# An audio tower kernel: loads, banks and step order of the opening, and the order of the last token steps

## The diff under test

In the opening: C_real and C_imag are loaded on the sync queue ahead of W_out, B_real, B_imag and theta stay on the ScalarE queue, and theta has a semaphore of its own. Each group of transposes of W_out has a PSUM bank of its own (the four banks of M among them), so the wait for VectorE's subtraction is gone; the subtractions go in the order LOW_WO, the groups in M's banks early, and the scalings of W_in are set between them. The first pass runs M's first three blocks row by row, the fourth after them. The products of sine and cosine are made by POOL instead of VectorE; ScalarE evaluates one sine early. The small shifts and comparisons move from the first token step to ahead of it, the b1 matmul into the third pass, the normalising of tile 1 ahead of the copies of M. In the last token steps: ScalarE copies xn ahead of the exponential and adds hx ahead of the token numbers; VectorE makes the weights ahead of the slots in step 12 and the maximum behind the statistics in the later ones; POOL makes the shift ahead of rs + 1 (in all steps) and moves the token numbers last. VectorE's subtractions for the first expert wait for the first gather.

```diff
-        p_woT = [p_logits, p_tok, bank[0], bank[1]]
         p_m = [p_attn, p_xfT, p_xnT, p_table]
+        p_woT = [z for pair in zip((p_logits, p_tok, bank[0], bank[1]), p_m) for z in pair]
...
+        LOW_WO = [1, 3, 0, 5, 7, 2, 4, 6]
...
+            for tile, source in ((s_cr, C_real), (s_ci, C_imag)):
+                sp.dma_start(tile, state_rows(source)).then_inc(state_loaded, 16)
             for m in range(KD):
                 sp.dma_start(w_out_sb[:, m, :], W_out[m * P:(m + 1) * P, :]).then_inc(w_out_loaded[m], 16)
...
+                    pool.tensor_scalar(minus_mean[0:R, :], mean[0:R, :], rs[0:R, :], -1.0, ALU.mult, ALU.mult).then_inc(done, 1)
                     if one_more is not None:
                         links(pool.tensor_scalar(one_more[0:R, :], rs[0:R, :], 1.0, None, ALU.add))
-                    pool.tensor_scalar(minus_mean[0:R, :], mean[0:R, :], rs[0:R, :], -1.0, ALU.mult, ALU.mult).then_inc(done, 1)
...
-                move_numbers(s + -4)
+                if not draining(s):
+                    move_numbers(s + -4)
...
+                if draining(s):
+                    move_numbers(s + -4)
...
+            pool.wait_ge(sincos_ready, 1)
+            pool.tensor_scalar(s_t1, s_sin, 0.0, None, ALU.mult).then_inc(made, 1)
+            chain(pool.tensor_scalar(s_cos, s_cos, 0.0, None, ALU.mult), 22)
+            pool.tensor_tensor(s_t2, s_cos, s_t1, ALU.subtract).then_inc(made, 1)
+            chain(pool.tensor_tensor(s_sin, s_cos, s_t1, ALU.add), 24)
+            pool.tensor_tensor(s_t2, s_t2, s_cr, ALU.mult).then_inc(made, 1)
+            chain(pool.tensor_tensor(s_sin, s_sin, s_ci, ALU.mult), 26)
+            pool.tensor_tensor(s_t2, s_t2, s_sin, ALU.subtract).then_inc(rest_made, 1)
...
                 norm_h(s + -1)
+                copy_T(s + -1, xn_transposed, p_xnT, xnT, attn_done, xnT_copied)
                 exp(s + -3)
+                add_hx(s + -1)
                 number_tokens(s + -4)
-                copy_T(s + -1, xn_transposed, p_xnT, xnT, attn_done, xnT_copied)
-                add_hx(s + -1)
...
-            for tile, source in ((s_br, B_real), (s_bi, B_imag), (s_cr, C_real), (s_ci, C_imag), (theta, A_theta)):
+            for tile, source in ((s_br, B_real), (s_bi, B_imag)):
+                act_e.dma_start(tile, state_rows(source)).then_inc(state_loaded, 16)
+            act_e.dma_start(theta, state_rows(A_theta)).then_inc(theta_loaded, 16)
...
+            act_e.activation(first_sine[:, :], minus_half[:, :], ACT.Sin)
             for g in range(GROUPS_WO):
-                if g == 2:
+                if g == 4:
                     angles()
                 raise_w_out(g)
-            act_e.wait_ge(rest_ready, 1)
-            act_e.copy(w_in_hi[:, :, D - 1], rest[:, :]).then_inc(w_in_hi_ready, 1)
             for k in range(KS):
                 act_e.wait_ge(w_in_scaled, k + 1)
                 act_e.copy(w_in_hi[:, k, 0:D - 1], w_in_sb[:, k, 0:D - 1]).then_inc(w_in_hi_ready, 1)
+            act_e.wait_ge(rest_ready, 1)
+            act_e.copy(w_in_hi[:, :, D - 1], rest[:, :]).then_inc(w_in_hi_ready, 1)
...
+            norm_x(Step(0, 1, 2))
             act_e.wait_ge(m_done, 1)
             for m in range(KD):
                 act_e.copy(m_hi[:, m, :], p_m[m][:, :]).then_inc(m_hi_ready, 1)
-            norm_x(Step(0, 1, 2))
...
-                if route:
+                if s.off > TILES:
+                    if norm_o:
+                        norm_o.stats()
+                        norm_o.aggregate()
+                    if route:
+                        route.maximum()
+                else:
                     route.maximum()
-                if norm_o:
                     norm_o.stats()
                     norm_o.aggregate()
...
+                if s.off == TILES:
+                    weigh_rows(route)
+                    place_slots(slots)
+                elif route:
+                    place_slots(slots)
+                    weigh_rows(route)
...
+            dve.wait_ge(state_loaded, 16 * 4)
+            links.chain(dve.tensor_tensor(s_br, s_br, s_cr, ALU.mult))
+            links.chain(dve.tensor_tensor(s_bi, s_bi, s_ci, ALU.mult))
+            links.chain(dve.tensor_tensor(s_br, s_br, s_bi, ALU.subtract))
+            links.chain(dve.tensor_reduce(gain[:, :], s_br, AX.X, ALU.add))
+            dve.wait_ge(theta_loaded, 16)
...
+            for n in range(4):
+                lower_w_out(LOW_WO[n])
+            scale_w_in(0)
+            lower_w_out(LOW_WO[4])
+            for j in range(1, KS // 2):
+                scale_w_in(j)
+                lower_w_out(LOW_WO[4 + j])
+            dve.wait_ge(rest_made, 1)
             dve.tensor_reduce(rest[:, :], s_t2, AX.X, ALU.add).then_inc(rest_ready, 1)
...
             for k in range(4, KX):
                 lower_w(k)
-            for m in range(KD):
-                lower_m(m)
+            links.chain(dve.tensor_scalar(same_i[:, :], same_i[:, :], HI.bit_length() - 1, None, ALU.arith_shift_right))
...
+            for m in range(KD):
+                lower_m(m)
             tile_steps(dve, step)
...
-            low_gate_up(first, 0)
             dve.wait_ge(over_ranked, 1)
...
-            low_gate_up(first, 1)
             dve.wait_ge(over_listed, 1)
...
+            dve.wait_ge(gathered[0], 16)
+            low_gate_up(first, 0)
             low_xeT(first)
+            low_gate_up(first, 1)
...
-                wait(pe, w_outT_lo_ready, g - 3)
...
             for k in range(KS):
                 pe.wait_ge(w_outT_hi_ready, GROUPS_WO - 1 if k < HALF_KS else GROUPS_WO)
-                pe.wait_ge(w_in_hi_ready, k + 2)
-                for m in range(KD):
+                pe.wait_ge(w_in_hi_ready, k + 1)
+                for m in range(KD - 1):
+                    if k == 0:
+                        pe.wait_ge(w_outT_lo_ready, LOW_WO.index(2 * m + 1) + 1)
                     m_part(k, m, w_in_hi, w_outT_hi, start=(k == 0))
+            pe.wait_ge(w_outT_lo_ready, LOW_WO.index(GROUPS_WO - 1) + 1)
+            pe.wait_ge(w_in_hi_ready, KS + 1)
+            for k in range(KS):
+                m_part(k, KD - 1, w_in_hi, w_outT_hi, start=(k == 0))
...
             for m in range(KD):
+                if m == 2:
+                    pe.wait_ge(b1_added, KX - 1)
+                    pe.matmul(p_logits[:, :], ones_f, b1_part, start=True, stop=True).then_inc(b1_done, 1)
                 for k in range(KS):
                     last = m_part(k, m, w_in_lo, w_outT_hi, stop=(k == KS - 1))
             last.then_inc(m_done, 1)
-            pe.wait_ge(b1_added, KX - 1)
-            pe.matmul(p_logits[:, :], ones_f, b1_part, start=True, stop=True).then_inc(b1_done, 1)
```

More of the change, by code:

```diff
@@ L151, in audio_tower @@
         minus_half = sb("minus_half", [P, 1])
+        first_sine = sb("first_sine", [P, 1])
         ring = sb("ring", [P, WRING, (KD + KI) * D])
@@ L261, in audio_tower @@
         b1_scaled, b1_added, b1_done, b_ready = sem("b1_scaled"), sem("b1_added"), sem("b1_done"), sem("b_ready")
-        state_loaded = sem("state_loaded")
+        state_loaded, theta_loaded = sem("state_loaded"), sem("theta_loaded")
         w_in_loaded, w_out_loaded = [sem(f"w_in_loaded{j}") for j in range(KS // 2)], [sem(f"w_out_loaded{m}") for m in range(KD)]
@@ L273, in audio_tower @@
         setup_links, angles_ready, sincos_ready = sem("setup_links"), sem("angles_ready"), sem("sincos_ready")
-        w_in_scaled, rest_ready, w_in_hi_ready, w_in_lo_ready, w_in_hi_used = sem("w_in_scaled"), sem("rest_ready"), sem("w_in_hi_ready"), sem("w_in_lo_ready"), sem("w_in_hi_used")
+        w_in_scaled, rest_made, rest_ready, w_in_hi_ready, w_in_lo_ready, w_in_hi_used = sem("w_in_scaled"), sem("rest_made"), sem("rest_ready"), sem("w_in_hi_ready"), sem("w_in_lo_ready"), sem("w_in_hi_used")
         w_clsT_done, w_clsT_copied = sem("w_clsT_done"), sem("w_clsT_copied")
@@ L410, in load_pieces, with state_rows @@
                 eng.dma_start(xt[t.slot(2)][a:z, :], x_rows[batch:batch + 1, patch:patch + z - a, :]).then_inc(x_loaded[t.slot(2)], 16)
+        def state_rows(source):
+            return source.rearrange("c d s -> (c d) s").rearrange("(p k) s -> p k s", k=KS)
+        LOW_WO = [1, 3, 0, 5, 7, 2, 4, 6]
         @block.sync
@@ L564, in step, with chain @@
                 rstd(s, h_links, var_h_ready, mv_h[:, 1:2], 1e-5, ve_h, rs_h, rs_h_ready, mv_h[:, 0:1], nm_h, hx_ready, rs1_h)
+                if draining(s):
+                    move_numbers(s + -4)
+            def chain(instruction, number):
+                instruction.then_inc(made, 1)
+                pool.wait_ge(made, number)
+            pool.wait_ge(sincos_ready, 1)
[6 more added lines that the diff above has]
+            pool.tensor_tensor(s_t2, s_t2, s_sin, ALU.subtract).then_inc(rest_made, 1)
             rstd_x(Step(0, 0, 2))
@@ L773, in raise_w_out @@
                 act_e.wait_ge(w_outT_done, g + 1)
```

(61 more changed lines are left out.)

## The computation

```python
x = x[:, :n_patch * 16, :].reshape(64, 23, 1024)            # 1472 tokens
h = layer_norm((layer_norm(x) * g1 + b1) @ W + b) * g2 + b2  # W 1024 x 512
# attention: one step of a state that starts at zero
xi = (layernorm(h) @ W_in.T)                                # W_in 1024 x 512
nr = cos(theta) * 0 - sin(theta) * 0 + B_real * xi
ni = sin(theta) * 0 + cos(theta) * 0 + B_imag * xi
y = sum(C_real * nr - C_imag * ni, axis=-1)
h = h + layernorm(h) + rmsnorm(y @ W_out.T) * norm_w        # W_out 512 x 1024
# experts: softmax over 32 real + 32 zero experts, top 8, 256 slots an expert
h = h + moe(layernorm(h), w_cls, bias, w_gate_up, w_down)
```

## Baseline

| | |
|---|---|
| median of 3 runs | 475.87 us (475.55 to 476.24) |
| profiled execution: time | 476.69 us |
| its span | 474.9 us |
| TensorE busy | 380.6 us (80%) |
| VectorE busy | 360.7 us (76%) |
| ScalarE busy | 287.6 us (61%) |
| POOL busy | 186.6 us (39%) |
| mean granted clock of TensorE | 0.924 |

### Its profile

The page is one execution under the profiler, slowest core; times in us unless marked ns, Lnnn a source line. Parts: engine busy times, 40 slices in busy tenths (PEclk is TensorE's granted clock), DMA queues, the critical chain, the costliest instruction groups (busy, mean ns, idle before and its releaser), DMA issues.

```text
span 474.9 us, 7890 instructions
## 1 busy us (share of the span) xinstructions
PE 380.6 (80%) x1838; PEld 295.6 (62%) x1838; DVE 360.7 (76%) x783; ACT 287.6 (61%) x460; POOL 186.6 (39%) x293
## 2 busy tenths in 40 slices
PE   3499979999989999663299999999999999999100
PEld 2488757778877777542167777676777777776000
DVE  0975876899898988766578888888888888887022
ACT  3547435665555555433278888888888788886100
POOL 4046224444444433311435444454554455422200
PEclk9999989999999999865589999999999999999855
DMA  8971479177221101111159999999999999994499
GB/s 307 302 172 37 162 237 321 46 223 224 91 92 68 46 33 37 50 43 35 47 185 295 325 370 324 318 325 349 337 347 366 329 298 358 367 291 55 62 406 351
DMA packets 50009, 102.48 MB, mean 216 GB/s; under 512 B 6731, under 2 KB 7371, under 8 KB 49968
## 3 DMA queue, kind: packets, MB, share of 16 engines
q1 hardware_dynamic: 42208, 90.54, 55.4%
q0 software_dynamic: 6752, 11.15, 11.6%
q10 hardware_dynamic: 1008, 0.34, 0.3%
HBM read 88.40 MB, written 19.32 MB: 227 GB/s over the span
## 4 chain that ended last, share of the span: by engine, by line
PE 19%; DVE 15%; issue 6%; DMA 5%; ACT 5%; ACTq 1%; SPq 1%; POOLq 0%; DVEq 0%
PE bank L1608 11%; DVE m_all L1337 7%; PE bank L1632 6%; ACT w_hi L831 3%; DMA ring<-odd_sums 3%; DVE w_lo L1342 2%; DVE xT_lo L1347 2%; PE bank L1592 2%; DVE xn L1331 1%; ACT late L843 1%; DMA small<-token_rows,slot_row 1%; DMA sums<-xt,row_idx 1%; DVE xnT_lo L1352 1%; SPq L486 1%; DVE ring L1399 0%
## 5 line engine op out<-in xcount | busy, mean ns | idle before, releaser
L1337 DVE TENSOR_TENSOR w_lo<-ring,w_hi 128x1024 fp32r<-128x1024 f32 x38 | 46.3, 1217 | 0.0
L1342 DVE TENSOR_TENSOR w_lo<-ring,w_hi 128x1024 fp32r<-128x1024 f32 x37 | 45.0, 1216 | 0.2 <-issue 0.2
L1337 DVE TENSOR_TENSOR m_all<-ring,m_all 128x1024 fp32r<-128x1024 f32 x36 | 43.9, 1218 | 0.0
L1608 PE MATMUL bank<-m_all,late 128*128 128x512 f32 x144 | 41.2, 408 | 1.0 <-issue 1.0
L831 ACT CAST w_hi<-ring 128x1024 fp32r<-128x1024 f32 x37 | 38.4, 1038 | 0.0
L825 ACT CAST w_hi<-ring 128x1024 fp32r<-128x1024 f32 x38 | 38.1, 1057 | 0.0
L825 ACT CAST m_all<-ring 128x1024 fp32r<-128x1024 f32 x36 | 36.1, 1057 | 0.2 <-issue 0.2
L1352 DVE TENSOR_TENSOR xnT_lo<-bank,late 128x256 fp32r<-128x256 f32 x37 | 15.7, 424 | 26.0 <-ACT late L843 25.1
L579 POOL DMA_INDIRECT small<-token_rows,slot_row x24 | 30.0, 1251 | 12.2 <-issue 12.2
L1463 PE MATMUL bank<-m_all,late 128*128 128x512 f32 x96 | 27.9, 436 | 5.3 <-ACT late L674 5.3
L1608 PEld LDWEIGHTS bank<-m_all,late 128*128 128x128 f32 x144 | 25.7, 188 | 7.1 <-issue 1.5
(11 more groups left out here) (260 smaller groups left out, 1054.2 us busy)
## 6 DMA issues: line engine op xcount, KB each, us to landing
ring<-in_L_ffn_w_gate_up_dram SPq DMA_DIRECT2D x37, 1024.0 KB, 8.1
ring<-in_L_ffn_w_down_dram SPq DMA_DIRECT2D x37, 512.0 KB, 9.9
xt<-in_x_dram SPq DMA_DIRECT2D x53, 64.0 KB
sums<-h SPq DMA_DIRECT2D x12, 256.0 KB, 2.0
odd_sums<-h SPq DMA_DIRECT2D x12, 256.0 KB, 3.3
token_rows<-xf SPq DMA_DIRECT2D x11, 272.0 KB, 2.2
ring<-sums SPq DMA_DIRECT2D x4, 736.0 KB, 8.3
ring<-odd_sums SPq DMA_DIRECT2D x4, 736.0 KB, 9.6
```

Source lines behind the costliest of these rows:

```text
L1337: dve.tensor_tensor(wgu_lo[u][:, half, :], wgu[w][:, half, :], wgu_hi[u][:, half, :], ALU.subtract).then_inc(wgu_lo_ready, 1)
L1342: dve.tensor_tensor(wdn_lo[u], wdn[w], wdn_hi[u], ALU.subtract).then_inc(wdn_lo_ready, 1)
L1608: last = pe.matmul(p_gu[u][:, :], (xeT_lo if part == 1 else xeT)[u][:, k, :], (wgu_lo if part == 2 else wgu_hi)[u][:, k, :], start=(part = ...
```

## A guess before measuring

TensorE was taken to set the pace from its first pass on, idle before that for VectorE. Opening 5.5, last token steps 2 and first gather 1.2 sum to 8.7, so 475.9 becomes about 467.2 us, range 463.5 to 471.0.

## Timing with the edit

The edit saved 2.4% of the run time.

The changed kernel takes 464.34 us (median of 4 runs, 464.12 to 464.65), the kernel before beside it 475.71 us: 11.4 us less, a ratio of 0.976 (95% interval 0.9743 to 0.9777). The profiled execution has a span of 462.8 us (before 474.9) and a mean granted clock of 0.929 (0.924). TensorE runs the same 1838 matmuls, in 373.9 us instead of 380.6, and VectorE is busy 360.6 us (360.7 before). The work is the same; what has gone is waiting, and some of the time that TensorE took for the same matmuls.

A forecast was written before the change was run, and what follows sets the result against it.

The forecast's parts named there:

- TensorE sets the pace where the change acts first: Opening: TensorE runs almost without a gap from 21.75 us, so bringing the first pass forward to 15.5 moves all that follows.
- the b1 chain and the landing of W: Opening: b1 sums on ScalarE and POOL and W's landing take back half a microsecond, turning minus 6 into minus 5.5.
- the theta load and the eight banks: Opening: theta issued third instead of fifth, and a bank per transpose group so none waits for VectorE; first pass at 15.5 us.
- The opening's term: First pass of M at 15.5 us instead of 21.75, estimate minus 6, less half a microsecond taken back: minus 5.5 us.
- The last token steps: Before the first gather: weights first save about 1.5 us, earlier copy of xn about 1, later maximum costs 0.5: minus 2.
- The half microsecond against them: Last token steps: the later maximum holds up the transposes of xf by about 0.5 us.
- The first gather: POOL's gather, 2.79 us beside a VectorE subtraction, gains 1.2 us with VectorE quiet; the moved subtractions should fit under transposes and first matmuls.
- The way to slower: x and W land too late for any opening gain and two subtractions, 2.4 us, land on the first expert's path: 478.3 us; slower 0.03.

## Looking back

### Why the direction came out and the pace-setter did not

The forecast was 8.7 us less, 467.2 us, in a range of 463.5 to 471.0; the kernel got 11.4 us faster, 464.34 us. **The main cause of the outcome** is a chain of VectorE's work that starts earlier and is shorter, with what hangs on it, in the opening: 6.2 us by tile 2, of which about 1.6 are TensorE's clock. Then come the new order of the last token steps (3.3 us) and a first gather that POOL issues undisturbed (0.9 us). Another 1.2 us lie in the steady token steps and 0.6 behind the gather, both without a known cause. Before rounding that is together the 12.1 us between the two profiled executions. The new load order alone, put into the old kernel, took 3.0 us off, and the old order of the last token steps, put back into the changed one, took 4.2 us on.

**The step that failed: "TensorE sets the pace where the change acts first".** The reasoning was that TensorE runs without a gap from the first pass of M on, so whatever brings that pass forward moves all that follows. TensorE was busy, but it was not what the rest waited for. The pass came 6.76 us earlier (at 14.99 us, where the prediction had 15.5) and the second 8.43, and then 4.5 us were given back in a wait of 2.30 us for POOL's b1 sum and a slow half pass. With the b1 matmul moved behind the pass, TensorE began tile 0's embedding another 4.26 us earlier and the total stayed at 464.88 us. What the token steps follow is another chain: the statistics of tile 0, which VectorE makes only when its opening work is done; the normalising on ScalarE; the eight scaled rows of W that ScalarE and POOL pass to each other; the parts of W and of the bias on VectorE. Its start moved from 25.09 to 20.30 us, by 4.8, VectorE's first part of W from 40.90 to 36.13, again by 4.8, and tile 0's bias matmul from 53.63 to 49.19, by 4.4. With eight small steps of VectorE (1.65 us) moved behind the first token step, tile 1's embedding started 1.9 us earlier. The prediction took off only half a microsecond for the b1 chain and the landing of W; that chain should have been the main term. That its 5.5 us for the opening lie so near to what was measured is in part luck, since they were worked out on another engine.

**What started VectorE earlier.** The prediction named the theta load and the eight banks together. With the new load order alone in the old kernel, the statistics came at 20.66 us and the kernel took 3.0 us less. With the banks alone put back to four the changed kernel took 464.29 us, so beside the rest of the change they are worth nothing; in the old kernel VectorE was busy without a gap from 11.96 to 25.09 us, so there too it was not the banks that held it. With the loads alone put back it took 465.74 us, 1.4 us more: the other changes had by themselves brought the statistics to 22.21. Among them POOL's sine products take six VectorE instructions out of that chain, and four steps for `gain` now run before theta lands. The two halves overlap, since both shorten the same chain. The new loads alone bring the statistics forward by 4.4 us, the rest alone by 2.9 and both together by 4.8, and in three variants with the new loads VectorE already waited there 0.4 to 1.0 us for x itself. On the load side, the Trainium skill's page "DMA: Bandwidth & Descriptors" (section "Queues, rings and completion order") says that each DMA engine alternates between the queues that have work, packet by packet. This case agrees so far that theta, with two loads fewer ahead of it on ScalarE's queue, landed 5.4 us after its issue instead of 8.8, while W_out was still on the sync queue.

**The opening's term, 5.5 us.** Measured 6.2 at tile 2's bias matmul (the last of the tile's embedding) and 7.3 at tile 11's, with two things in it that the prediction lacked. One is TensorE's clock: in the old kernel and in the one with the new loads alone the first product with M waits 2.89 us and then runs eight matmuls in 2.91 and 3.02 us, with the granted clock down to 0.50 (1.2 of 2.4 GHz); in every variant of the changed kernel they take 2.12 to 2.13 us. From there to tile 2's bias matmul it is 10.04 us with the new loads alone and 8.40 after, so 1.6 us, and it was not the wait that went, as a variant with a wait of 2.88 us still ran at 1.00. In the variants the slow stretch lies in the third pass or in tile 1's embedding. There it cost nothing: in three variants with a slow embedding it is 17.36 to 17.38 us from its start to tile 2's bias matmul, and 17.38 in the changed kernel, whose slow stretch lies in the third pass.

The other is the stretch from tile 2 to tile 11, 113.49 us before and with the new loads alone, 112.27 to 112.33 in every variant of the changed kernel: 1.2 us. The matmuls in it are the same and the granted clock is 1.00 throughout, but TensorE is busy 105.6 us in it instead of 106.3, and its waits for ScalarE's xf are 6.7 us in all instead of 7.2. POOL's new order is not its cause, nor is any of these, each undone by itself: the loads, the banks, the place of the small steps or of the b1 matmul, the order of the last steps. What every variant of the changed kernel still has, beside POOL's sine products and the order of the opening, is one more small SBUF buffer (`first_sine`), declared ahead of the ring of weights and all that follows it; none of the variants leaves it out. The cause stays open, and so does what placed the slow stretch.

**The last token steps, 2 us.** Measured 3.3 (from 40.64 to 37.31 us between the last bias matmul and the first gather), and 3.5 in the same stretch by putting the old order back, with which the kernel took 468.54 us. Both gains were as forecast or a little more. With the weights first, 1.65 us went between the first use of the positions and the scaling of the attention output (1.5 forecast). With the copy of xn ahead of the exponential, the last product with M waited 1.3 us less (1 forecast). The half microsecond against them did not show: from the end of the sum h to the transposes of xf it is 3.9 us before and 3.8 after.

**The first gather, 1.2 us.** Measured 0.9: it took 1.32 us of POOL instead of 2.79, and its rows came after 4.10 us instead of 4.98. With the subtractions beside it again the gather took 2.81 us and its rows came after 5.10. The two subtractions behind it fitted in: from the rows to the end it is 238.4 us after, 238.5 with them beside the gather and 239.0 before. The Trainium skill's page "SBUF — State Buffer" (section "SBUF: two separate sides") says that a VectorE instruction with two SBUF inputs and a GpSimd one that reads SBUF lock each other out for a whole instruction. The subtraction reads two SBUF buffers and the gather its row numbers from SBUF, and the gather's extra 1.5 us agree with it; the subtraction stayed at 1.20 us, so only one of the two was seen to wait.

**The way to slower**, 478.3 us, would have needed x and W to land too late and the subtractions to be exposed. x did bind in three variants, at about 20 us, but only after 4.8 us or more had been gained at the statistics, and the subtractions cost nothing behind the gather.

### What to carry to other kernels

An engine that is busy without a gap need not be the one that the rest waits for: before a term of the sum rests on it, follow what the next stage waits for back through the other engines, here to statistics that sat at the end of VectorE's opening program. Small inputs on which a serial chain starts belong ahead of the large loads, and two changes that shorten one chain are not to be added up. In the last steps of a pipeline, where no new tile comes in, put what the longest chain waits for ahead of all else on each engine; here that was more than a quarter of the gain.

### What the runs showed of the hardware that was not expected

- TensorE's granted clock fell after different waits in different kernels. It fell at the first product with M after 2.89 us of idle time in two kernels, and did not at the same place after 2.88 us in another, which had slowed down in the third pass. A variant that takes a wait away can meet the slow stretch elsewhere: 3.73 us for eight matmuls instead of 2.08.
- The first pass of M took 9.94 us before, 10.32 with the new loads alone and 9.32 with the loads undone, against 8.25 in two other variants, though the granted clock is shown as 1.00. Busy time and matmuls of a stretch of it before, with the granted clock behind them:

```profile
23.00:25.00 2.00, 2.00 (x6) 1.00 1.06 209
```

There are six matmuls in these 2 us, and eleven in the 2.5 us from 26.5 on. The cause was not tested.
